# A four-layer graph network on one core: the stores of gathered value rows by quads of tiles

### What does this kernel compute?

```python
def _transformer_conv(x, src, dst, Wq, bq, Wk, bk, Wv, bv, Ws, bs):
    q = x @ Wq + bq
    k = x @ Wk + bk
    v = x @ Wv + bv
    skip = x @ Ws + bs
    logits = jnp.sum(q[dst] * k[src], axis=-1) * (1.0 / jnp.sqrt(d))
    m = jax.ops.segment_max(logits, dst, num_segments=n)
    e = jnp.exp(logits - m[dst])
    z = jax.ops.segment_sum(e, dst, num_segments=n)
    alpha = e / jnp.maximum(z[dst], 1e-16)
    agg = jax.ops.segment_sum(alpha[:, None] * v[src], dst, num_segments=n)
    return agg + skip
...
for l in range(3):
    h = _transformer_conv(h, src, dst, Wq[l], bq[l], Wk[l], bk[l], Wv[l], bv[l], Ws[l], bs[l])
    if l < 2:
        h = jax.nn.relu(h)
```

### What was edited?

SyncE stores the value rows by quads (4 tiles, 256 KB) in place of halves of a turn, each after its own quad has been transposed. There are four semaphores for the stores in place of two; GpSimd waits for the store of the quad that it overwrites, and a load for the store of the quad that it reads. In SyncE's program each quad's store stands ahead of the load of the same quad number.

```diff
-        c_stored = [signal(f"stored{h}") for h in range(2)]
+        c_stored = [signal(f"stored{q}") for q in range(QUADS)]
...
                     if stashed:
-                        pool.wait_ge(c_stored[q // 2].sem, c_stored[q // 2].turn(i, 16, 0))
+                        pool.wait_ge(c_stored[q].sem, c_stored[q].turn(i, 16, 0))
...
-            def store(t, h):
-                sp.wait_ge(c_turned.sem, c_turned.turn(t, QUADS, 2 * h + 2))
+            def store(t, q):
+                sp.wait_ge(c_turned.sem, c_turned.turn(t, QUADS, q + 1))
                 sp.sem_inc(c_sp_issue.sem, 1)
-                sp.dma_start(stash[bass.ds(t * 2 + h, 1)].rearrange("a p (s d) -> (a p) s d", d=D),
-                             G[:, h * HALF:(h + 1) * HALF, D:2 * D]).then_inc(c_stored[h].sem, 16)
+                part = q % 2 * QUAD * D
+                sp.dma_start(stash[bass.ds(t * 2 + q // 2, 1), :, part:part + QUAD * D].rearrange("a p (s d) -> (a p) s d", d=D),
+                             G[:, q * QUAD:(q + 1) * QUAD, D:2 * D]).then_inc(c_stored[q].sem, 16)

             def load(t, q):
-                sp.wait_ge(c_stored[q // 2].sem, c_stored[q // 2].turn(t, 16, 16))
+                sp.wait_ge(c_stored[q].sem, c_stored[q].turn(t, 16, 16))
...
             with sp.Fori(0, LAG - 1) as i:
-                store(i, 0)
-                store(i, 1)
+                for q in range(QUADS):
+                    store(i, q)
             with sp.Fori(0, EVEN_TURNS) as i:
                 for q in range(QUADS):
-                    if q % 2:
-                        store(i + (LAG - 1), q // 2)
+                    store(i + (LAG - 1), q)
                     load(i, q)
-            stores = [(QUADS * t + 2 * h + 1, 0, t, h) for t in range(EVEN_TURNS + LAG - 1, TURNS) for h in range(2)]
+            stores = [(QUADS * t + q, 0, t, q) for t in range(EVEN_TURNS + LAG - 1, TURNS) for q in range(QUADS)]
```

### What does the profiler show before the change?

The page is one execution under the profiler, slowest core; times in us unless marked ns, Lnnn a source line. Parts: engine busy times, 40 slices in busy tenths (PEclk is TensorE's granted clock), DMA queues, the critical chain, the costliest instruction groups (busy, mean ns, idle before and its releaser), DMA issues. The chain is left out here.

```text
span 9497.5 us, 119571 instructions
## 1 busy us (share of the span) xinstructions
PE 5898.2 (62%) x30345; PEld 4488.1 (47%) x30345; DVE 4731.0 (50%) x20399; ACT 2249.4 (24%) x5949; POOL 4937.7 (52%) x5131
## 2 busy tenths in 40 slices
PE   4111587655555565555565555556888887888887
PEld 3111244335444544445454444445555555666665
DVE  6222696624444443444452444445443444666666
ACT  0000363211010330101141110024333333344333
POOL 5666305255555445555535555553646464566664
PEclk6555798767766776777676667677999999777777
DMA  9000343245444544445444444454555554211111
GB/s 318 17 1 0 74 127 84 67 131 151 147 146 145 150 137 143 147 142 154 148 152 130 147 147 147 145 150 138 176 150 176 159 182 140 55 45 45 45 45 45
DMA packets 911843, 1151.30 MB, mean 121 GB/s; under 512 B 143281, under 2 KB 676465, under 8 KB 911249
## 3 DMA queue, kind: packets, MB, share of 16 engines
q1 hardware_dynamic: 689440, 673.54, 23.4%
q0 software_dynamic: 202464, 461.07, 17.5%
q10 hardware_dynamic: 19346, 9.66, 0.4%
HBM read 882.09 MB, written 261.74 MB: 120 GB/s over the span
## 5 line engine op out<-in xcount | busy, mean ns | idle before, releaser
L500 POOL DMA_INDIRECT G<-table_kv,idx x2496 | 2383.7, 955 | 2280.1 <-issue 930.2
L1716 DVE SCALAR_TENSOR_TENSOR sums<-ramp,place,bank 128x128 f32<-128x128 f32 x2496 | 717.0, 342 | 2209.0 <-remote 1659.3
L1633 PE MATMUL bank<-qT,slab 128*128 x4992 | 944.3, 349 | 635.9 <-ACT slab L1602 513.7
L1633 PEld LDWEIGHTS bank<-qT,slab 128*128 128x128 f32 x4992 | 853.3, 257 | 715.3 <-issue 714.9
L2150 POOL DMA_INDIRECT G<-table_h,src_idx x864 | 826.3, 956 | 689.1 <-issue 229.7
L1602 ACT COPY slab<-bank 128x512 f32<-128x512 f32 x624 | 364.4, 585 | 3440.1 <-remote 2173.1
L500 POOL DMA_INDIRECT G<-table_h,idx x832 | 828.9, 996 | 558.0 <-ACT idx L490 281.2
L1677 PE MATMUL bank<-OH,sums 128*128 128x128 f32 x3648 | 732.7, 364 | 508.6 <-DVE sums L1856 426.5
L1677 PEld LDWEIGHTS bank<-OH,sums 128*128 128x128 f32 x3648 | 641.2, 264 | 568.9 <-DVE sums L1856 478.3
L2134 PE MATMUL bank<-sums,qT 128*128 128x418 bf16 (+1 forms) x3528 | 717.6, 340 | 154.2 <-issue 105.2
L1623 PE MATMUL bank<-ident,G 128*128 128x128 f32 x2496 | 597.9, 353 | 321.9 <-DMA G<-table_kv,idx 242.6
(11 more groups left out here) (355 smaller groups left out, 9962.4 us busy)
## 6 DMA issues: line engine op xcount, KB each, us to landing
stash<-G SPq DMA_DIRECT2D x312, 512.0 KB
sums<-stash SPq DMA_DIRECT2D x624, 256.0 KB
sums<-adjacency SPq DMA_DIRECT2D x294, 522.5 KB
adjacency<-same SPq DMA_DIRECT2D x49, 1184.0 KB
same<-adjacency SPq DMA_DIRECT2D x90, 522.5 KB
G<-table_kv,idx POOLq DMA_INDIRECT x2496
sums<-adjacency SPq DMA_DIRECT2D x48, 408.0 KB
table_kv<-G SPq DMA_DIRECT2D x72, 256.0 KB, 3.3
```

What stands on the lines that cost most here:

```text
L500: pool.indirect_dma_start(G[:, s, 0:width], None, tab, bass.IndirectOffsetOnAxis(ap=idx[:, s:s + 1], axis=0)).then_inc(c_gather[s].sem, 16)
L1633: ins = pe.matmul(bank[2 + q % 2][:, (s % QUAD) * P:(s % QUAD + 1) * P], KT[:, s, :], w, start=True, stop=True)
L1716: ins = dve.scalar_tensor_tensor(scratch[:, s, :], ramp[:], place[:, n * QUAD + s:n * QUAD + s + 1], bank[2 + q % 2][:, s * P:(s + 1) * P] ...
```

### What were the times without the change?

| what | before |
|---|---|
| median of 3 runs | 9520.46 us (9516.98 to 9525.58) |
| profiled execution: own time | 9499.45 us |
| profiled execution: span of the profile | 9497.5 us |
| GpSimd busy | 4937.7 us (52%) |
| TensorE matmul busy | 5898.2 us (62%) |
| VectorE busy | 4731.0 us (50%) |
| ScalarE busy | 2249.4 us (24%) |
| `stash<-G` stores | 312 of 512.0 KB |
| `sums<-stash` loads | 624 of 256.0 KB |

### What was expected?

The prediction took the attention layers' loop of gather, transposes, store and next gather as the bound. From 382 us for faster landing and up to 1250 us for an escaped hold-up it took some 400 us: 9120 us, between 8720 and 9500.

### What happened to the run time?

The edit saved 1.8% of the run time.

| what | before | after |
|---|---|---|
| median of 5 runs | 9520.46 us (9516.98 to 9525.64) | 9334.95 us (9330.89 to 9352.87) |
| ratio to before, 95% interval | | 0.9815 [0.9801, 0.9828] |
| profiled execution: own time / span | 9499.45 / 9497.5 us | 9352.87 / 9351.1 us |
| stores of value rows | 312 of 512 KB | 624 of 256 KB |

What follows compares the result with a forecast made beforehand.

Steps and rivals of the forecast that it cites:

- the loop gather, transposes, store, next gather: Attention layers: a 16-tile turn lasts about 29.9 us, GpSimd alone would need 20.0; most of the difference is the store wait.
- the store would leave as late as before: SyncE in the attention layers: if held up as long as now, the first store still goes at about 4026 us.
- a hold-up of SyncE after two loads: SyncE issues the store only at 4026.03 us, after two loads spanning 21.16 us; the quad was transposed by about 4009.9.
- a store ahead of its load escapes it: First quad's store escapes SyncE's hold-up: up to the whole wait of about 8 us goes, some 1250 us, TensorE returning much.
- half the bytes land in half of 4.90 us: GpSimd's wait from store issue to going on, 4.90 us, halves with store size: 2.45 us a turn, 382 us.
- the 156 waits that it assumed: Attention layers: one wait of 7 to 9 us for the store in each of 156 turns of 16 tiles.
- the extra stores could cost SyncE 172 us: 312 additional stores hold SyncE about 0.55 us each, delaying loads and TensorE's sums: 172 us, 9690 us; slower given 0.19.

### Why was the prediction right in direction and twice too large?

**The main cause.** In the attention layers GpSimd gathers in runs of about 12, and a run ends when the next quad of its buffer still has to be stored. The store waits for TensorE's transposes, but SyncE and ScalarE get TensorE's signals late while gathers follow each other without a pause: from the recorded end of a quad's transposes to ScalarE's copy of them it took 7 us in the mean where 6 or more gathers had begun in the 10 us before, and under 1 us where at most 2 had. So the store leaves some 2 us after the run's last gather has ended, and GpSimd stands for that and for the landing. The change shortened the second part: 4.59 to 3.59 us from a store's issue to the next gather. It also let GpSimd go on after its own quad's store. Its long waits became 5.58 us in place of 6.90, 224 in place of 199, and the idle time ahead of all quads, above the usual 0.30 us each, fell from 1321 to 1192 us.

Two runs divide the gain. With both quads' stores issued only when the second quad was transposed, 0.7% of the time was won instead of 1.85%; with GpSimd waiting for both stores of a half, nothing (0.9993, interval to 1.0007). So storing in two parts brought about two fifths and the separate, earlier issue the rest, and both only where GpSimd waits for one quad's store. Whether the rest comes from not waiting for the second quad's transposes or from the place ahead of a load was not separated.

**That the loop gather, transposes, store, next gather bounds these layers: borne out.** 130.8 of the 146.4 us between the two profiled spans lie in the idle time before the gathers, and one wait added to GpSimd's part of the loop took 5% off the whole time.

**That the store would leave as late as before: about right, for a reason that the prediction did not have.** It spoke of a hold-up of SyncE after two loads, and of a chance that a store ahead of its load escapes it. It did not: in the long waits the store left 2.31 us after the last gather before the change and 2.00 us after it. With the loads also put two quads later in SyncE's program the kernel took 0.9756 of the time before, some 0.6% less than without that, and the wait sat in the stores. What holds SyncE is TensorE's late signal: one added wait (GpSimd gathers a quad only when ScalarE has copied the transposed keys of the quad two before), which keeps the runs near 8 gathers, cut the mean lateness from 5.1 to 2.0 us and the time to 0.9473 of that before.

**That half the bytes land in half of 4.90 us, 2.45 us a turn or 382 us: the step that failed.** In the mean of all long waits the time from a store's issue to the next gather shrank by 1.0 us, from 4.59 to 3.59, and not by 2.45. Two points on a line give, as an estimate, 2.6 us that do not go with size and 1.0 us for each 256 KB; the prediction scaled the whole. With 1.0 us for each of the 156 waits that it assumed, one a turn, the same sum would have been 156 us, near the 185.5 us measured. The nearness is partly luck: there were 199 such waits, not 156, then 25 more, and the early store adds its share.

The Trainium skill, "DMA: Bandwidth & Descriptors", section "Anatomy of one DMA — SWDGE (gpsimd) path", puts a transfer at about 2.0 us and its bytes over 436 GB/s. By it, as an estimate, halving 512 KB saves 0.6 us of 3.2. The trace agrees in kind, a large part that does not shrink, and has more of both, 2.6 us and 1.0 us, with GpSimd's restart in them and SyncE's queue in place of GpSimd's.

**That the extra stores could cost SyncE 172 us: did not come about.** With all 624 stores, but issued where the 312 were, the kernel was still 0.7% faster than before. SyncE waits for over 1200 us in its loads between 2400 and 7700 us of the changed kernel, which leaves room for 312 more issues.

**The range** reached down to 8720 us for a hold-up that the change would dissolve. Some 5% was indeed to be had, but elsewhere: with the runs kept short, the kernel took 0.9473 of the time with stores by quads and 0.9488 with the old stores by halves, each against the kernel before on its own chip. Once the runs are short, the change under study is worth nothing that these intervals show.

**What stays open.** Why TensorE's signals come late during a run of gathers is not settled. It is not the bytes: with half of each row gathered, the lateness stayed at 5.0 us. The rows speak against late matmuls: in 135 of 238 late quads VectorE took up eight later matmuls, over 1 us of recorded work, within 0.3 us of ScalarE's copy, so the earlier work seems to have been done before its signal came. Whether the lateness goes with GpSimd's gather instructions or with the transfers that they start was not separated, and a gather of another kind was not tried. Nor is it shown through which waits the store in two parts won its 0.7%: in that run's trace the landing was shorter, but the stores left later after the last gather (3.34 us in the mean), and the kernel before has no trace from that chip.

### What carries over to other kernels?

Before halving a transfer on a loop's path, split its time from issue to release into the part that goes with bytes and the part that does not; only the first halves. Where a transfer leaves late, ask what its issuer waited for and compare the recorded end of the work with the first reaction of any engine that waits for it: here they lay up to 17 us apart. An engine that runs ahead until its buffer is full may itself delay what would free the buffer, and then a wait that keeps it shorter can pay.

### What was not expected of the hardware?

While GpSimd's indirect gathers follow each other every 1.25 us, other engines react to TensorE's work up to 17 us after its recorded end (before the change). The reactions often come together, once the run is over: two quads whose transposes are recorded 12 us apart were copied 0.6 us apart, and copies over 3 us late began a median of 2.4 us after the end of the gather last ended (2.6 us before the change). Where at most 2 gathers had begun in the 10 us before, the copy came a median of 0.04 us after the recorded end. The lateness fell when the runs of gathers were kept short (from 5.1 to 2.0 us in the mean), and not when their bytes were halved (5.0 us).
